# Triples on TensorE as eight 64x32 arrays in place of four 64x64 arrays

**Profiler page.** How to read it: one execution, slowest core, us unless ns; L and a number is a source line. 1 busy time by engine, 2 the same in 40 slices (tenths; PEclk the granted TensorE clock), 3 DMA queues, 4 the chain that set the end, 5 groups by cost and what they waited for, 6 DMA issues and landing times.

```text
span 480.0 us, 25232 instructions
## 1 busy us (share of the span) xinstructions
PE 434.5 (91%) x11009; PEld 395.6 (82%) x11009; DVE 366.0 (76%) x1460; ACT 292.1 (61%) x791; POOL 301.1 (63%) x311
## 2 busy tenths in 40 slices
PE   3687636798999999999999999999999999999997
PEld 2355526587999999999989898899999999999996
DVE  8979899968887979696949595969788697965000
ACT  2357356453676767585848476666657676859633
POOL 5877787777777777777777777777777770000000
PEclk9798796989999999999999999999999999999999
DMA  8900100412112121212121111211111210000000
GB/s 268 292 14 14 17 10 14 128 39 39 20 20 39 22 39 21 41 18 43 17 44 16 25 35 22 38 22 38 23 37 22 41 19 11 7 9 7 8 8 2
DMA packets 31021, 18.58 MB, mean 39 GB/s; under 512 B 21648, under 2 KB 29760, under 8 KB 30784
## 3 DMA queue, kind: packets, MB, share of 16 engines
q1 hardware_dynamic: 19808, 10.54, 8.0%
q0 software_dynamic: 9728, 5.00, 7.1%
q10 hardware_dynamic: 1376, 1.44, 1.0%
HBM read 15.53 MB, written 0.04 MB: 32 GB/s over the span
## 4 chain that ended last, share of the span: by engine, by line
PE 78%; DVE 12%; issue 1%; ACT 0%; DVEq 0%
PE ps_t L835 28%; PE ps_z L862 22%; PE ps_s L848 10%; PE ps L897 6%; DVE one_hot L396 4%; PE ps L887 3%; PE ps L888 3%; DVE prod L557 2%; DVE prod L563 2%; PE ps L904 2%; PE ps_z L872 1%; DVE late L476 1%; PE ps L885 1%; DVE et L528 1%; PE ps_z L870 1%
## 5 line engine op out<-in xcount | busy, mean ns | idle before, releaser
L382 POOL DMA_INDIRECT gathered<-in_tbl,idx_all x304 | 300.3, 988 | 95.0 <-issue 92.3
L661 ACT ACTIVATE tt<-ps_t 32x96 f32<-32x96 f32 (+5 forms) x528 | 200.6, 380 | 128.9 <-PE ps_t L835 101.1
L835 PE MATMUL ps_t<-bd,prod 64*45 64x54 f32 (+1 forms) x8192 | 160.9, 224 | 16.7 <-issue 11.5
L835 PEld LDWEIGHTS ps_t<-bd,prod 64*64 64x64 f32 (+1 forms) x8192 | 142.8, 134 | 35.2 <-issue 20.9
L862 PE MATMUL ps_z<-tt,cw 128*128 128x128 f32 x928 | 122.1, 281 | 0.7 <-ACT late L725 0.7
L862 PEld LDWEIGHTS ps_z<-tt,cw 128*128 128x128 f32 x928 | 109.8, 192 | 3.9 <-issue 1.3
L557 DVE TENSOR_TENSOR prod<-et,ps_e 128x16 f32<-128x16 f32 (+3 forms) x832 | 94.6, 193 | 0.0
L396 DVE TENSOR_SCALAR one_hot<-ids_b,row_no 125x896 bf16<-125x896 f16 x160 | 94.4, 666 | 0.1
L563 DVE TENSOR_TENSOR prod<-et,ps_e 128x256 f32<-128x256 f32 (+2 forms) x192 | 81.9, 482 | 1.1
L516 DVE TENSOR_REDUCE gathered<-ps_s 128x128 f32<-128x384 f32 (+1 forms) x32 | 16.1, 502 | 62.0 <-PE ps_s L848 62.0
L848 PE MATMUL ps_s<-hot_table,one_hot 125*128 125x96 bf16 x1056 | 53.8, 211 | 9.6 <-DVE one_hot L396 7.3
(11 more groups left out here) (110 smaller groups left out, 220.8 us busy)
## 6 DMA issues: line engine op xcount, KB each, us to landing
gathered<-in_tbl,idx_all POOLq DMA_INDIRECT x304
ids_b<-hot_ids SPq DMA_DIRECT2D x14, 224.0 KB
late<-tt SPq DMA_DIRECT2D x144, 6.5 KB
w2t<-in_w2t SPq DMA_DIRECT2D x2, 832.0 KB, 12.9
tt<-in_hot SPq DMA_DIRECT2D x1, 1120.0 KB, 13.1
late<-in_wt ACTq DMA_DIRECT2D x2, 512.0 KB
gathered<-in_wa SPq DMA_DIRECT2D x1, 840.0 KB, 7.2
tt<-in_wb SPq DMA_DIRECT2D x1, 840.0 KB, 9.1
```

The costliest lines, as they stand in the source:

```text
L382: pool.indirect_dma_start(out=gathered[:, b, f * DIM:(f + 1) * DIM], out_offset=None, in_=tables[f], in_offset=bass.IndirectOffsetOnAxis(a ...
L661: return nc.scalar.activation(dst, src, ACT.Copy)
L835: last = nc.tensor.matmul(ps_t[n][first:end, u * SIDE:(u + 1) * SIDE, j * COLS:(j + 1) * COLS], prod[h][rows, r - h * HR, BASE[n] + first: ...
```

**Starting point.**

- time, median of 3: 483.01 us
- the profiled execution: its own time, its span: 482.34 us, 480.0 us
- mean granted TensorE clock: 0.968
- TensorE products busy: 434.5 us (91%), 11009 records
- TensorE weight loads busy: 395.6 us (82%), 11009 records
- VectorE, ScalarE, GpSimd busy: 366.0, 292.1, 301.1 us
- L835 products (triples): 160.9 us busy, 8192 records
- L862 products (`z2_part`): 122.1 us busy, 928 records

**Task.**

```python
def _cin_layer(x_prev, x0, W, b):
    return jnp.einsum('bik,bjk,hij->bhk', x_prev, x0, W) + b[None, :, None]
# e: (2048, 26, 32), gathered from 26 tables by ids
x1 = _cin_layer(e, e, W1, b1)        # H1 = 128
x2 = _cin_layer(x1, e, W2, b2)       # H2 = 128
z = jnp.sum(jnp.concatenate([x1, x2], axis=1), axis=-1)
h = jnp.concatenate([z, dense_ctx], axis=1)
h = jnp.maximum(h @ W_top1 + b_top1, 0.0)      # 272 -> 512
h = jnp.maximum(h @ W_top2 + b_top2, 0.0)      # 512 -> 256
y = h @ W_top3                                 # 256 -> 1
```

**Patch.** The column range of `prod` is cut into pieces of 32 (`BLOCK`) in place of two pieces that meet at column 64 (`ARRAY`). For n = 0 the pieces are 32, 32, 32 and 13 columns, for n = 1 four times 32. Rows stay in two halves of 64, so that each sample position has eight products where it had four.

```diff
                 for j in range(GR):
                     r = g * GR + j
-                    for first, end in ((0, ARRAY), (ARRAY, ROWS[n])):
+                    for first in range(0, ROWS[n], BLOCK):
+                        end = min(first + BLOCK, ROWS[n])
                         for u in range(QUADS // SIDE):
                             rows = slice(u * ARRAY, (u + 1) * ARRAY)
                             last = nc.tensor.matmul(
                                 ps_t[n][first:end, u * SIDE:(u + 1) * SIDE, j * COLS:(j + 1) * COLS],
                                 prod[h][rows, r - h * HR, BASE[n] + first:BASE[n] + end],
                                 bd[p][rows, r, :, :], start=True, stop=True)
                 last.then_inc(t_done[n], 1)
```

**Effect.** Slower: a run takes 40.1% more time than it did.

The changed kernel takes 672.23 us (median of 4, 667.73 to 675.19), against 480.69 us for the kernel before on the same chip. The ratio is 1.4011, 95% interval 1.3862 to 1.4161: slower by 40%, beyond the range of the prediction. The profiled execution took 671.89 us, with a span of 669.6 us.

What follows compares the result with a forecast made beforehand. The prediction took TensorE's fixed cost per instruction as the bound: 64 more records at 16.8 ns add 1.07 us a group, over some 112 groups 120 us on 483, making 603, said as 600 us, range 490 to 630.

Steps and rivals of the forecast that it cites:

- TensorE bounds every stage of the steady part: In a stage at 300 to 327 us, the whole chain of waits is TensorE's, at the full 2.4 GHz clock.
- a slower kernel because of the number of instructions: 128 weight loads and 128 products a group, double the number, lengthen the kernel to 600 us; chance of over 2% slower 0.78.
- the width of the weights does not set the pace: In the triples, a group takes 1.07 or 1.08 us whether the last array takes 45 columns or 64.
- the rival of an array waiting for its own weight load: In the triples, 32 columns fewer save 13 ns a 67 ns round, 27 us in all: 456 us; over 2% faster 0.07.
- the equal time of 45 and 64 columns: Groups for n = 0 and n = 1 take equal time; under the weight-load rival, the first array, 64 columns in both, explains it.
- a fixed part hidden by eight arrays: In the triples, the fixed part belongs to each array, eight hide it as four do: near 483 us; within 2% 0.15.
- the 16.8 ns of a record: In the triples, each record's time on the chain, taken as TensorE's fixed cost per instruction for handing over a load and product.
- each group 1.07 us longer: In the triples, 64 more records a group at 16.8 ns each add 1.07 us to every group.
- 112 groups: Of 128 groups of triples, some 112 count in full, adding 120 us to 483.
- idle time swallow them: The 16 groups of the first two stages lie partly in TensorE's idle time, so they were left out of the 120 us.

**Why the prediction was too low.**

**The main cause.** The changed kernel is bounded by how fast TensorE's own instructions reach it. It needs 150 blocks of 16 KB where it needed 86, and a block rarely starts sooner than 3.4 us after the one before it. From the fifth on they start every 4.1 us on average; before the change it was 5.0 us. The part of the chain of waits in which TensorE waits for nothing that the profile shows went from 1% to 15%. Of 100 breaks of over 0.33 us between two instructions, 68, 80 us together, lie at one and the same place in every 256 instructions, and each ends 2.2 to 3.9 us after the start of the fetch that landed last; before the change there was one at that place, 0.5 us. Arrays of 64x64 with as many instructions as the change, each product cut in two along its streamed side, took 678.47 us, against 672.23 for the change and 480.69 before; arrays of 64x32 with about the old number, half of the triples left out, took 480.1 us. And 1408 instructions that do nothing, waits long since met, cost 4.8 us in the kernel before and 26.8 us in the changed one (24 us by the ratios), where the stands at that place grew from 80 to 101 us.

**What bounds the kernel before, and the direction.** That TensorE bounds every stage of the steady part was right, and so was the forecast of a slower kernel because of the number of instructions. That the width of the weights does not set the pace was not right. With only two of the four pieces of 32 columns computed, 64 records on four arrays took 0.90 us in place of 1.07, though they stream the same 54 columns. That is 0.17 us, close to the 0.2 us a group that the rival of an array waiting for its own weight load had named; as that rival said, the equal time of 45 and 64 columns is no proof against it, since the first array has 64 in both. By their times, 456 us and 483 us, this rival and that of a fixed part hidden by eight arrays both fell: neither counted the supply of instructions, and even a group of the changed kernel with no break in it took 1.35 us, more than the 1.07 of before.

**The step that failed.** The prediction took the 16.8 ns of a record as "the cost of handing a load and a product to TensorE, per instruction, whatever its size", and made each group 1.07 us longer. Neither half holds. Where instructions were at hand, a group of 128 narrow records went through in 1.33 us, 10.4 ns each (the 15 groups with no break in them had a median of 1.35), so handing them over costs less than 16.8. That is 0.3 us more for a group, some 30 us over 112 groups by estimate, and the greater part of the 190 us is not of this kind. Where instructions were not at hand, a tenth of the groups took over 4 us. By the start times the eight groups of a stage took 9.6 us before and 19.9 us after: 1.30 us more for each, not 1.07. So the direction was right, but the cost per instruction that was to bring it accounts for about a sixth of the 190 us; the term that the sum lacked, the supply of instructions, is the larger one. With 64x64 arrays a part that does not hang on the streamed columns does exist: within a run of products they start 14.6 ns apart in the median, at 54 streamed columns as at 27. The figure was read from a kernel whose TensorE was never short of instructions, so it could not hold the limit that the change ran into. The packets of the instruction queue stood in the page and were not used: 86 in 480 us.

**The sum.** From the start times of the stages: the 13 from the third on take 482.8 us in place of 329.4, 153 us more where the prediction's 1.07 us for 104 groups gives 111. The first two stages take 22 us more, and the prediction had let idle time swallow them; their triples alternate with waits for ScalarE, but each group took 1.8 to 4.9 us. The end, from the last stage's start, takes 13 us more, and the rest, 1.5 us, lies ahead of the first. Together they make the 190 us between the spans.

**A second effect inside it.** The clock falls after stands of TensorE: the stretch from 110 to 440 us has a mean granted clock of 0.96 where it was 1.00. At 0.50 for a twelfth of these 330 us, 26 us, it costs at most half of them, 13 us. Over the whole span it was at 0.50 for about 88 us where it was 31 before, so at most 29 us of the 190. In the trace TensorE stood from 504.82 to 507.44 us, and the granted clock was 0.72 from 508 to 510 us and 0.50 from 510 to 512 us; the effect was not tried alone.

The Trainium skill, "Runtime: NRT & Kernel Launch", section "Instruction fetch mechanics", says that an engine's instruction memory is refilled in blocks of 16 KiB, 256 instructions, by a DMA queue of the sequencer's own. By that rule the stands should recur every 256 instructions, and here 68 of 100 do. The same section says that the fetch is hidden because instructions are issued more slowly than they are fetched. Here it is not hidden: TensorE ran 256 instructions in 1.33 us, and only one interval in twenty between blocks was shorter than 3.4 us, so the measurement decides.

**What stays open.** Why the blocks hardly start closer than 3.4 us was not tried; a transfer takes about 1.1 us of it, and the shortest interval was 3.2 to 3.3 us in every kernel, the one before included. Breaks of 0.14 to 0.28 us inside the triples are 150 in the changed kernel, 34 us together, where 20 and 4.5 us were before; nearly all lie ahead of the end of the gathers. They are not explained, and the kernel without gathers was not run. The run with 64x64 arrays for one half of the fields and 64x32 for the other, half of the added instructions, took 568.58 us, close to half of the added time; it agrees with a nearly linear cost, and a floor of 3.7 us alone would have given less, 500 to 545 us. Four more products of 256 streamed columns in each of 14 stages of the changed kernel, 25 us of work, added 11.8 us, so TensorE's own work is not free there either. How much of the loss is standing and how much slower running between the stands, the runs do not part: by the start times the first 16 products after a stand come 7.7 ns apart in the median, and 16 from the 33rd on come 13.9 ns apart. The 80 us of stands are the part that was counted.

**What to carry to other kernels.**

Count the instructions of the busiest engine before splitting its work: here a block of 256 TensorE instructions, 128 loads and products, cost 4 us of supply, so by this estimate products that average under about 30 ns are fed too slowly if they last for long. Compare the packets of the instruction queue with the span of a stage; where they came near one in 4 us here, smaller arrays, shorter streams and even waits long since met all cost time by their number of instructions. A pace read while an engine has room to spare says nothing of the limit that lies behind it.

**What the runs showed of the hardware.**

- On four arrays each, float32 products of 54 streamed columns are quicker with narrow weights: 64 records took 0.90 us with 64x32 arrays, against 1.07 us with 64x64.
- With 64x64 arrays the pace within a run does not depend on the streamed columns: records start 14.6 ns apart in the median, with 27 columns as with 54.
- TensorE can start loads and products faster than one pair in 16.8 ns: 128 pairs in 1.33 us. The Trainium skill, "TensorE: Matmul & The Clock Gate", section "Wait — 56ns, not 53.3ns?", says that start-to-start never drops below about 25 ns. This trace does not agree for products that go to different arrays, 10.4 ns here.
- A wait that is met costs a place in the stream: 1408 of them cost 20 to 22 us more in the kernel short of instructions than in the kernel before.
- A block of TensorE's instructions was usable 2.2 us or more after its fetch began, and blocks started 3.4 us or more apart in nineteen of twenty cases.
